# Attention shares: the second head turned in 32x32 blocks on VectorE and carried by DMAs, weighed eight units behind

## The diff under test

TensorE turns only the first head's shares (four transposes a unit), into one of two PSUM buffers, and ScalarE copies them out into a ring of ten units. The second head's shares are turned by VectorE, 32x32 block by block, from SBUF to SBUF; this leaves the blocks in the wrong partition groups, and for each pair of heads (four units) 16 DMAs of 64 KB, 32 partitions by 2 KB, carry each block to its group. The weighing comes eight units behind the turning in place of two, `v` has four buffers in place of two, and the output projection and what follows it sit eight units later in a batch. GpSimd scales the second head before the first.

```diff
+        BLOCK = 32
+        LAG = 8
+        T_RING = LAG + 2
+        V_RING = 4
+        GROUPS = P // BLOCK
+        MOVES = 16 * GROUPS * GROUPS
...
-        v = sb("v", [P, 2, TPB, P])
+        v = sb("v", [P, V_RING, TPB, P])
...
-        probs_t = sb("probs_t", [P, 4, 2, TPB, P])
+        probs_t = sb("probs_t", [P, T_RING, TPB, P])
+        blocks = sb("blocks", [P, 2, TPB, TPB, TPB, BLOCK])
+        moved_t = sb("moved_t", [P, 2, TPB, TPB, TPB, BLOCK])
...
-        AT_PROJECT, AT_ROW_FLIP, AT_LOGITS, AT_FLIP = 2, 6, 10, 26
+        AT_PROJECT, AT_ROW_FLIP, AT_LOGITS, AT_FLIP = 10, 14, 18, 26
...
+            def move(n):
+                sp.wait_ge(blocked, TPB * (n + 1))
+                if n >= 2:
+                    sp.wait_ge(summed, TPB * (n - 1))
+                for a in range(GROUPS):
+                    for k in range(GROUPS):
+                        sp.dma_start(moved_t[k * BLOCK:(k + 1) * BLOCK, n % 2, a, :, :, :],
+                                     blocks[a * BLOCK:(a + 1) * BLOCK, n % 2, k, :, :, :]).then_inc(moved[n % 2], 16)
...
-                for h in range(2):
+                for h in (1, 0):
                     pool.tensor_scalar(probs[:, g % 4, h, :], probs[:, g % 4, h, :], inv[:, g % 4, h:h + 1], None,
                                        ALU.mult).then_inc(evened, 1)
...
             def exps(i, g, h):
                 act.wait_ge(maxed, i * NU + g + 1) if h == 0 else None
+                act.wait_ge(blocked, i * NU + g - 3) if h == 1 and i * NU + g >= 4 else None
...
-            def turn_half(i, g, first):
-                dve.wait_ge(turned, i * NU + g + 1)
-                dve.wait_ge(summed, i * NU + g - 3) if not first or g >= 4 else None
-                dve.tensor_copy(probs_t[:, g % 4, 1, :, :], pt_ps[:, 1, :, :]).then_inc(turn_out_dve, 1)
+            def block_turn(i, g):
+                n = i * NPAIR + g // 4
+                dve.wait_ge(evened, 2 * (i * NU + g) + 1)
+                dve.wait_ge(moved[n % 2], MOVES * (n // 2)) if g % 4 == 0 and n >= 2 else None
+                dve.transpose(blocks[:, n % 2, :, g % 4, :, :].rearrange("p k t q -> p t k q"),
+                              probs[:, g % 4, 1, :].rearrange("p (t k c) -> p t k c", t=TPB,
+                                                              c=BLOCK)).then_inc(blocked, 1)
...
             def turn(i, g, first):
                 pe.wait_ge(evened, 2 * (i * NU + g) + 2)
-                for h in range(2):
-                    for kt in range(TPB):
-                        ins = pe.transpose(pt_ps[:, h, kt, :], probs[:, g % 4, h, kt * P:(kt + 1) * P], ident[:, :])
+                pe.wait_ge(turned_out, i * NU + g - 1) if not first or g >= 2 else None
+                for kt in range(TPB):
+                    ins = pe.transpose(pt_ps[:, g % 2, kt, :], probs[:, g % 4, 0, kt * P:(kt + 1) * P], ident[:, :])
...
-            def weigh(i, g, first):
+            def weigh(i, g):
                 j, t = g // 4, g % 4
+                n = i * NPAIR + j
+                pe.wait_ge(turned_out, i * NU + g + 1)
                 if t == 0:
+                    pe.wait_ge(moved[n % 2], MOVES * (n // 2 + 1))
+                    pe.wait_ge(v_out, n + 1)
+                    pe.wait_ge(o_out, n) if n else None
                 for kt in range(TPB):
                     for h in range(2):
+                        shares = moved_t[:, n % 2, :, t, kt, :] if h else probs_t[:, (i * NU + g) % T_RING, kt, :]
                         ins = pe.matmul(o_ps[h * DH:(h + 1) * DH, t * P:(t + 1) * P],
-                                        v[:, j % 2, kt, h * DH:(h + 1) * DH], probs_t[:, g % 4, h, kt, :],
+                                        v[:, j % V_RING, kt, h * DH:(h + 1) * DH], shares,
...
-                    for behind in (g - 2, g - 1) if g % 2 == 0 else ():
+                    for behind in (g - LAG, g - LAG + 1) if g % 2 == 0 else ():
...
-            weigh(NB - 1, NU - 2, False)
-            weigh(NB - 1, NU - 1, False)
+            for behind in range(NU - LAG, NU):
+                weigh(NB - 1, behind)
```

More of the change, by code:

```diff
@@ L973, in attention @@
         turned = sem("turned")
-        turn_out_act = sem("turn_out_act")
-        turn_out_dve = sem("turn_out_dve")
+        turned_out = sem("turned_out")
+        blocked = sem("blocked")
+        moved = [sem("moved_even"), sem("moved_odd")]
         summed = sem("summed")
@@ L994, in attention @@
         NU = NPAIR * TPB
-        AT_PROJECT, AT_ROW_FLIP, AT_LOGITS, AT_FLIP = 2, 6, 10, 26
-        AT_ROW_STATS, AT_ROW_NORM = 3, 5
-        AT_KEYS = {11: 0, 12: 1, 13: 2}
+        AT_PROJECT, AT_ROW_FLIP, AT_LOGITS, AT_FLIP = 10, 14, 18, 26
+        AT_ROW_STATS, AT_ROW_NORM = 11, 13
+        AT_KEYS = {19: 0, 20: 1, 21: 2}
         AT_NORM = {14: 0, 16: 1, 18: 2, 20: 3, 22: 4}
@@ L1009, in _, with store @@
                 sp.dma_start(dst, src).then_inc(c["last"][1], 16)
-            for i in range(NB):
+            def move(n):
[6 more added lines that the diff above has]
+                                     blocks[a * BLOCK:(a + 1) * BLOCK, n % 2, k, :, :, :]).then_inc(moved[n % 2], 16)
+            def store(i):
                 sp.wait_ge(x3_done, i + 1)
@@ L1015, in _ @@
                 sp.dma_start(rows_t[:, bass.ds(i * TPB, TPB), 0:P], xl[:, :, :]).then_inc(row_stored, 16)
+            for i in range(NB):
+                for j in range(NPAIR):
+                    move(i * NPAIR + j)
+                    if j == AT_PROJECT // TPB and i:
+                        store(i - 1)
+            store(NB - 1)
             sp.wait_ge(x3_stored, 16 * NB)
@@ L1084, in turn_half @@
                 act.wait_ge(turned, i * NU + g + 1)
-                act.wait_ge(summed, i * NU + g - 3) if not first or g >= 4 else None
-                act.activation(probs_t[:, g % 4, 0, :, :], pt_ps[:, 0, :, :], ACT.Copy).then_inc(turn_out_act, 1)
+                act.wait_ge(summed, i * NU + g - T_RING + 1) if not first or g >= T_RING else None
+                act.activation(probs_t[:, (i * NU + g) % T_RING, :, :], pt_ps[:, g % 2, :, :],
+                               ACT.Copy).then_inc(turned_out, 1)
             def o_copy(i, j):
@@ L1109, in sequence @@
                         turn_half(i, g, first)
-                    if g % 4 == 1:
-                        if g > 1:
-                            o_copy(i, g // 4 - 1)
+                    if g % 4 == 3:
+                        j = (g - LAG) // 4
+                        if j >= 0:
+                            o_copy(i, j)
                         elif not first:
-                            o_copy(i - 1, NPAIR - 1)
+                            o_copy(i - 1, NPAIR + j)
                     if g == AT_FLIP and more:
@@ L1125, in _ @@
             sequence(NB - 1, False, False)
-            o_copy(NB - 1, NPAIR - 1)
+            for j in range(NPAIR - LAG // 4, NPAIR):
+                o_copy(NB - 1, j)
             row_flip(NB - 1)
@@ L1189, in v_copy @@
                 dve.wait_ge(v_made, n * NPAIR + j + 1)
-                dve.wait_ge(summed, n * NU + 4 * j - 4) if not first or j >= 2 else None
-                dve.tensor_copy(v[:, j % 2, :, :].rearrange("p k d -> p (k d)"), m_ps[:, :]).then_inc(v_out, 1)
+                dve.wait_ge(summed, n * NU + 4 * (j - V_RING + 1)) if not first or j >= V_RING else None
+                dve.tensor_copy(v[:, j % V_RING, :, :].rearrange("p k d -> p (k d)"), m_ps[:, :]).then_inc(v_out, 1)
             def maxes(n, g):
@@ L1265, in sequence @@
                         invert(i, g + 2)
-                    turn_half(i, g, first)
+                    block_turn(i, g)
                     if g % 4 == 3:
@@ L1363, in turn @@
                 pe.wait_ge(evened, 2 * (i * NU + g) + 2)
-                if not first or g:
-                    pe.wait_ge(turn_out_act, i * NU + g)
-                    pe.wait_ge(turn_out_dve, i * NU + g)
-                for h in range(2):
-                    for kt in range(TPB):
-                        ins = pe.transpose(pt_ps[:, h, kt, :], probs[:, g % 4, h, kt * P:(kt + 1) * P], ident[:, :])
+                pe.wait_ge(turned_out, i * NU + g - 1) if not first or g >= 2 else None
+                for kt in range(TPB):
+                    ins = pe.transpose(pt_ps[:, g % 2, kt, :], probs[:, g % 4, 0, kt * P:(kt + 1) * P], ident[:, :])
                 ins.then_inc(turned, 1)
-            def weigh(i, g, first):
+            def weigh(i, g):
                 j, t = g // 4, g % 4
-                pe.wait_ge(turn_out_act, i * NU + g + 1)
-                pe.wait_ge(turn_out_dve, i * NU + g + 1)
+                n = i * NPAIR + j
+                pe.wait_ge(turned_out, i * NU + g + 1)
                 if t == 0:
-                    pe.wait_ge(v_out, i * NPAIR + j + 1)
-                    pe.wait_ge(o_out, i * NPAIR + j) if not first or j else None
+                    pe.wait_ge(moved[n % 2], MOVES * (n // 2 + 1))
+                    pe.wait_ge(v_out, n + 1)
```

(16 more changed lines are left out.)

## The program it belongs to

```python
xn = rms_norm(x, gamma)            # after a layer norm
q, k, v = split(xn @ w_qkv)        # 16 heads of 64
sim = einsum('bhid,bhjd->bhij', q * scale, k)
attn = softmax(sim)                # the "shares", 512 x 512 for each head
out = einsum('bhij,bhjd->bhid', attn, v) @ w_out
```

## Where the time went without the edit

| What | Before |
| --- | --- |
| median of 3 runs | 3731.76 us (3730.63 to 3734.12) |
| profiled execution, its span | 3731.61 us, 3728.9 us |
| TensorE matmul, busy | 3272.0 us (88%) |
| GpSimd, busy | 2761.1 us (74%) |
| VectorE, busy | 2697.9 us (72%) |
| ScalarE, busy | 2176.1 us (58%) |
| a 64 KB load, issue to landing | 1.8 us |
| a 256 KB store, issue to landing | 2.3 us |

### Profiler output for the unedited kernel

How to read it: one execution, slowest core, us unless ns; L and a number is a source line. 1 busy time by engine, 2 the same in 40 slices (tenths; PEclk the granted TensorE clock), 3 DMA queues, 4 the chain that set the end, 5 groups by cost and what they waited for, 6 DMA issues and landing times. The chain is left out here.

```text
span 3728.9 us, 68217 instructions
## 1 busy us (share of the span) xinstructions
PE 3272.0 (88%) x25409; PEld 2291.9 (61%) x25409; DVE 2697.9 (72%) x4195; ACT 2176.1 (58%) x4229; POOL 2761.1 (74%) x1790
## 2 busy tenths in 40 slices
PE   3788888888887999999999999999999999647775
PEld 1344444434434778778877877888778778534553
DVE  4999999999993766776677667666766676696541
ACT  5788888888872555555555555555555555104443
POOL 3777787777772978887888788878887887306776
PEclk8999999999998999999999999999999999888887
DMA  4001001001000000000000000000000000103444
GB/s 128 29 29 34 33 24 38 30 24 39 29 23 18 1 7 7 2 7 7 7 2 7 7 7 1 7 7 7 2 7 7 5 3 7 38 1 70 86 91 71
DMA packets 75448, 88.71 MB, mean 24 GB/s; under 512 B 17568, under 2 KB 56224, under 8 KB 75040
## 3 DMA queue, kind: packets, MB, share of 16 engines
q1 hardware_dynamic: 56736, 69.93, 6.1%
q0 software_dynamic: 18432, 14.95, 2.9%
HBM read 68.34 MB, written 16.52 MB: 23 GB/s over the span
## 5 line engine op out<-in xcount | busy, mean ns | idle before, releaser
L1043 POOL TENSOR_SCALAR b_probs<-b_probs,b_inv 128x512 f32<-128x512 f32 x1024 | 1585.8, 1566 | 364.7 <-DVE b_inv L1200 363.0
L1079 ACT ACTIVATE b_probs<-b_s_ps,b_neg_max 128x512 f32<-128x512 f32 x1024 | 695.4, 694 | 649.4 <-DVE b_neg_max L1195 649.4
L341 POOL TENSOR_TENSOR choice_place<-a_h,a_c_row 128x1024 f32<-128x1024 f32 x256 | 545.8, 2134 | 233.9 <-DVE a_h L688 228.8
L1195 DVE TENSOR_REDUCE b_neg_max<-b_s_ps 128x2 f32<-128x1024 f32 x512 | 602.2, 1217 | 68.0 <-PE b_s_ps L1357 67.9
L783 PE MATMUL a_y_ps<-choice_place,a_ident_f 128*128 128x512 f32 x1024 | 512.8, 624 | 106.6 <-POOL choice_place L341 94.4
L688 DVE TENSOR_TENSOR_SCAN a_h<-key_home,a_drive 128x1024 f32<-128x1024 f32 x256 | 584.6, 2283 | 25.3
L1369 PE MATMUL b_pt_ps<-attention_ident,b_probs 128*128 128x128 f32 x4096 | 558.6, 279 | 13.1 <-POOL b_probs L1043 12.7
L1369 PEld LDWEIGHTS b_pt_ps<-attention_ident,b_probs 128*128 128x128 f32 x4096 | 438.5, 141 | 146.8 <-issue 102.9
L1357 PE MATMUL b_s_ps<-b_k_t,b_q_t 64*128 64x256 f32 x4096 | 513.7, 390 | 1.9 <-ACT b_probs L1079 1.9
L1381 PEld LDWEIGHTS b_o_ps<-b_probs_t,b_v 128*64 128x64 f32 x8192 | 441.9, 137 | 114.9 <-ACT b_probs_t L1086 72.8
L1381 PE MATMUL b_o_ps<-b_probs_t,b_v 128*64 128x128 f32 x8192 | 503.8, 276 | 0.0
(11 more groups left out here) (226 smaller groups left out, 4525.9 us busy)
## 6 DMA issues: line engine op xcount, KB each, us to landing
a_c_row<-a_c_rows SPq DMA_DIRECT2D x64, 512.0 KB, 3.7
c_w<-in_e_w SPq DMA_DIRECT2D x48, 256.0 KB
out<-x_all SPq DMA_DIRECT2D x16, 256.0 KB, 2.3
token_rows<-b_xl SPq DMA_DIRECT2D x16, 256.0 KB, 2.3
c_w<-in_e_w SPq DMA_DIRECT2D x48, 64.0 KB
token_rows<-x_all SPq DMA_DIRECT2D x1, 1536.0 KB, 11.5
c_xg<-token_rows,c_slot_token POOLq DMA_INDIRECT x96, 2.7
out<-c_yw,c_slot_token POOLq DMA_INDIRECT x96
```

Of the source, the lines that this page charges most:

```text
L341: pool.tensor_tensor(hc[:, n % 2, :, :], h[:, n % 4, :, :], c_row[:, n, :].unsqueeze(1).to_broadcast([P, 2, SEQ]), ALU.mult).then_inc(hc_m ...
L1043: pool.tensor_scalar(probs[:, g % 4, h, :], probs[:, g % 4, h, :], inv[:, g % 4, h:h + 1], None, ALU.mult).then_inc(evened, 1)
L1079: ins = act.activation(probs[:, g % 4, h, :], s_ps[:, g % 2, h, :], ACT.Exp, bias=neg_max[:, g % 2, h:h + 1], accum_out=sums[:, g % 2, h:h ...
L1195: dve.tensor_reduce(neg_max[:, g % 2, :], s_ps[:, g % 2, :, :], AX.X, ALU.max, negate=True).then_inc(maxed, 1)
```

## Measured

Change in run time: -3.7%.

| | Before | After |
| --- | --- | --- |
| median | 3731.72 us (3730.63 to 3734.12, 4 runs) | 3594.35 us (3594.03 to 3599.01, 4 runs) |
| ratio | 1 | 0.9634, 95% interval 0.9617 to 0.9651 |
| span of the profiled execution | 3728.9 us | 3592.6 us |
| one batch of attention, steady | 124.32 us | 114.62 us |

The kernel became 137 us faster. The time of a batch is read from an instruction that runs once in each batch, ScalarE's copy of the turned, normalised rows: here are its lines from the tile's view, first of the kernel before and then of the kernel after (shortest, median and longest duration in ns, then first and last start in us).

A forecast was written before the change was run, and what follows sets the result against it. TensorE was taken to bound attention at 125 us a batch; at about 112 us after, 13 us saved 16 times, 208 us, less 8 us of drain, gives 3,530 us, 8 times in 10 between 3,450 and 3,640 us.

The forecast's parts named there:

- what four transposes are worth: TensorE in attention: half of the 279.2 us that eight batches spend on 2,048 transposes, 17.5 us a batch saved.
- the wait for GpSimd: Attention: TensorE's lighter pairs of units, near 6 us, wait for GpSimd's 6.26 us and a 6.5 us loop; 13 us saved.
- the block turn and the DMAs: Attention: block turn about like the 686 ns copy, VectorE near 87 us a batch; a pair's DMAs under 10 us, hidden.
- The danger that was named: VectorE in attention: a block turn of 2.5 us makes it the bound at 145 us a batch, kernel about 4,050 us.
- what the ends cost: End of the kernel: the DMAs show some 8 us once, when the last batch drains.

## Afterwards

### Why the prediction was right in its direction and its range, and where it was too low

**The main cause: TensorE does four transposes fewer a unit (128 query rows of a pair of heads, 32 units a batch), and it was the bound.** Attention before kept TensorE busy 99.5% of the time. With nothing changed but that TensorE leaves out the second head's transposes, the kernel took 3601.03 us against 3731.8 us; the whole change took 3594.35 us. With the change in place and each of its four transposes done twice, the time went back to 3738.77 us. VectorE's block turns, the DMAs and the longer lag of the weighing are what makes it possible to leave the transposes out; in sum they gain next to nothing.

**The term that was mis-sized: what four transposes are worth.** The prediction took the group's busy time, 279.2 us for 2,048 transposes, and halved it: 17.5 us a batch. TensorE's busy time in a batch fell from 123.68 us (99.48% of 124.32 us) to 110.40 us (96.32% of 114.62 us), by 13.3 us. Over 16 batches this term alone is 16 x 4.2 = 67 us too large, where the whole miss is 64 us (3,530 us forecast, 3594.35 us measured); the others are smaller, and partly against each other. The timeline shows why half of the group's busy time is not what half of the transposes are worth. In the kernel before (start us, us, engine, line, what):

```profile
2044.91 1.09 PE L1369 MATMUL b_pt_ps<-attention_ident,b_probs 128*128 128x128 f32 x8
2045.84 1.02 PE L1332 MATMUL b_m_ps<-b_xn_t,attention_w_q 128*128 128x512 f32 x2
```

and in the kernel after, with the same work behind the transposes:

```profile
2125.73 0.66 PE L1403 MATMUL b_pt_ps<-attention_ident,b_probs 128*128 128x128 f32 x4
2126.22 1.02 PE L1369 MATMUL b_m_ps<-b_xn_t,attention_w_q 128*128 128x512 f32 x2
```

The next matmul starts 0.93 us after a run of eight began and 0.49 us after a run of four began: each transpose left out is worth 0.44 / 4 = 0.11 us, though one takes 273 ns (the median) from start to end, since they overlap. The group's busy time, 1.09 us for a run of eight, also counts the last 0.16 us of each run, in which the next work already runs; a run of four has the same tail (0.66 us, 0.17 us of it), so halving the 1.09 us takes off too much. Four fewer are worth 0.44 us a unit, 32 x 0.44 = 14.1 us a batch, near the 13.3 us that the busy time lost. The Trainium skill, "TensorE: Matmul & The Clock Gate", Part 4, gives about 275 ns for a 128x128 bf16 transpose in one kernel's context. The trace agrees with that as the duration of one in float32, 273 ns, but as a price of four fewer it would give 4 x 0.275 = 1.1 us a unit, over twice what the runs of eight and four show.

**Right in kind and nearly in size: the wait for GpSimd.** The prediction let the 17.5 us shrink by 4.5 us to 13 us, because GpSimd's two units take 6.26 us and scores, maxima, exponentials, inverses and scaling form a loop only two units deep, so that TensorE's lighter pairs of units would wait. TensorE's idle time rose from 0.6 to 4.2 us a batch. Waits of the kernel after, from 1,400 to 2,800 us (total us, times, longest):

```profile
POOL b_probs L1072 <- DVE b_inv L1233: 149.7, 133, 6.4
...
PEld b_pt_ps L1403 <- POOL b_probs L1072: 98.9, 184, 1.1
```

TensorE's weight loads wait for the scaled shares 184 times in these 12 batches, always briefly. GpSimd itself waits for inverses; its longest wait, 6.4 us, comes once a batch, just behind the output projection, while TensorE makes no scores. With GpSimd scaling half of the columns TensorE's idle time went to 0.9 us a batch and the kernel to 3529.18 us: that GpSimd's scaling holds TensorE is shown by this, that the depth of the loop decides how much is argued, since no run changed it. That the 3,530 us of the forecast were reached there is chance. Some of the waiting does not show as idle time: in that run TensorE's busy time, too, was 0.8 us a batch shorter, 109.63 us in place of 110.40 us, probably waits shorter than the tail of the matmul before them. By the idle time a batch's gain is 13.3 us less 3.6 us of new waits, 9.7 us, where 13 us was forecast; 0.8 us of the new waits are for ScalarE's copy of the normalised rows, which the prediction did not name.

**Right: the block turn and the DMAs are not on the path of a batch.** The danger that was named, a block turn of 2.5 us that makes VectorE the bound, didn't come: it took 692 ns (median) for 512 four-byte elements per partition. The Trainium skill, "Vector Engine (DVE) Microarchitecture Reference", section 3.8, says that the reorder array in front of the engine's banks, when it transposes, is pipelined to sustain one element per cycle per lane. The trace agrees in that the turn takes as long as a plain copy of 512 elements, 686 ns. With 4 of the 16 DMAs in place of all, TensorE's busy and idle time in the batches stayed the same, with 24 GB/s of traffic in place of 79, and the kernel took 3587.65 us. The 16 DMAs of a pair took longer than forecast, 10.7 us to issue and 2.0 us to land where under 10 us in all was forecast, yet the weighing, eight units behind, waited for them only once, at the very end.

**Too small: what the ends cost.** The prediction had 8 us once for the drain. From the last of ScalarE's once-a-batch copies to the last residual, the addition of a batch's result to its sequence, it took 147.2 us before (3206.2 - 3059.0) and 150.8 us with the change (3068.6 - 2917.8); less a steady batch of each (124.3 and 114.6 us) that is 22.9 and 36.2 us, 13 us more. With the transposes alone left out it was 137.1 us, less 116.1 us: 21.0 us. The timeline of the last batch:

```profile
3041.61 0.71 DVE L1240 STREAM_TRANSPOSE b_blocks<-b_probs 128x512 f32<-128x512 f32 x1 [2.37 <-POOL b_probs L1072]
...
3055.11 0.29 PE L1417 MATMUL b_o_ps<-b_probs_t,b_v 128*64 128x128 f32 x1 [4.64 <-DMA b_moved_t<-b_blocks]
```

The last block turn ends at 3042.3 us and the weighing of its pair begins at 3055.1 us. From 3032.5 to 3053.6 us the sync queue issues the last two pairs' 32 DMAs without a break, one each 0.66 us, where 0.47 us was taken from loads at the kernel's start; and the last eight units are weighed with no other work of TensorE's between. With a quarter of the DMAs these ends were 6.1 us shorter. A part that the prediction did not have is TensorE's clock. Twice in the drain, just after TensorE had stood idle for 1.3 us and for 4.6 us, the granted clock was at its lower level (0.50, 1.2 GHz) for some 3.4 us, as in this stretch from 3,056 to 3,058 us (busy us and instructions of TensorE's matmuls, its weight loads, VectorE, ScalarE and GpSimd, then the clock, the DMA share and GB/s):

```profile
3056.00:3058.00 2.00, 2.00 (x23) 2.00 (x21) 0.00 (x0) 0.00 (x0) 0.00 (x0) 0.50 0.00 0
```

The weighing's matmuls then took 0.42 us where they take 0.27 us, and each of the last two pairs took 5.4 us, where two units at the full clock take 1.9 us in the middle of attention: by these figures, an estimate, some 1.5 us for each of the two pairs.

The sum with the measured terms: 16 x 9.7 = 155 us, less 13 us at the end, is 142 us, and 137 us was measured. Of the remaining difference, 4.3 us are seen in the profiled execution ahead of attention: its last instruction before it started at 1189.4 us, against 1185.1 us before. The change does not touch that part, the profiles of the other runs have it at 1184.0 to 1186.6 us, and why it came late in this one stays open. Set against the forecast: 16 x 3.3 = 53 us from the batches, where a wait forecast 0.9 us too large hides by chance a part of the mis-sized transposes, 5 us from the drain and these 4 us make up 62 of the 64 us. Whether the 1.5 us a batch that the change gains beyond the transposes come from the lag or from VectorE wasn't tried.

### What to carry to other kernels

Price the removal of some instructions from a pipelined run by the difference between a long and a short run, from the first start to the start of what follows, not by the mean duration of one and not by the run's busy time divided by its count: here 0.11 us a transpose, where these give 0.27 us and 0.14 us. When the engine at the bound loses a tenth of its work, look at the next one, and at what it waits for; here GpSimd, busy 82% of the time, and the loop through it took back about a quarter of what TensorE gave. A detour over DMAs that is hidden in the middle is paid once at the end; take the pitch of its issues from DMAs of the same kind where a trace has them (here 0.66 us each, in place of 0.47 us for the loads at the start), and look at TensorE's granted clock there, which by the estimate above cost some 3 us here.

### What the runs showed of the hardware that was not expected

VectorE turned 128x512 float32 elements in 32x32 blocks, from SBUF to SBUF with a scattered order of blocks, in 692 ns, as fast as it copies as many from PSUM (686 ns). GpSimd's scaling of a head took 1563 ns with 79 GB/s of DMA traffic and 1566 ns with 6 GB/s. Halving its columns cut it only to 927 ns; by a straight line through the two sizes, an estimate, about 0.29 us of it does not depend on the size (2 x 927 - 1563 = 291 ns). DMAs of 64 KB between partitions of SBUF started 0.63 us apart in the median over the whole attention stage, and 0.66 us apart on average in the last 32; they landed 2.0 us after their issue in the median.
